# Row stores spread over the last stage, first maxima fetched by SyncE, and a first tile that begins without maxima

### What is the reference?

```python
x = x + conv3x3_int8(gn(x))          # L0
x = x + spectral_mix(gn(x))          # L1
x = x + dynamic_5x5(gn(x))           # L2
x = x + L3(gn(x))

def L3(x):                           # the last stage
    patches = unfold(x, K=3, stride=2)
    x1 = patches.max(axis=1)         # over the 32 channels: 9 planes ("maxima")
    x2 = patches.max(axis=2)         # over the rows of a patch
    x3 = patches.max(axis=3)         # over the columns of a patch
    y = relu(bn(conv_w @ concat(x1, x2, x3)))
    return mean(patches * y, over the 9 taps), laid out 2x2
```

### Which lines change?

Chunks 0, 1 and 2 are stored ahead of the pairs, after which chunks 3 to 7 are stored one each after the loads of pairs 1, 3, 5, 7 and 9. Each chunk has a semaphore of its own, and the plane loads wait for the chunk that they need. The planes of the second pair are loaded before chunks 1 and 2 are stored. SyncE, not ScalarE, issues the fetch of the first maxima. TensorE's first tile issues the four products without maxima for six groups, then waits for the maxima and adds the fifth product of each. SyncE's loop over the pairs and the first round of TensorE's loop are written out.

```diff
-                def load_next(j, p, planes=True):
-
-                    u8 = j * (2 * RP) + RP * (p + 1)
-                    if planes:
-                        hold(sp, s_fmax, b * NT + j * 4 + (2 * p + 2))
-                        load_planes(u8 + RP, p)
-                    hold(sp, s_pd, b * (9 * NT) + j * 36 + (18 * p + 18))
-                    load_maxima(sp, u8, (p + 1) % 2)
-                    load_pixels(u8, (p + 1) % 2)
-
-
-                for e in range(NCH):
-                    sp.wait_ge(s_gn3, b * NCH + (e + 1))
+                def store_rows(e):
+
+                    hold(sp, s_gn3, b * NCH + (e + 1))
                     r0 = 0 if e == 0 else 1 + CR * e
                     r1 = HO + 2 if e == NCH - 1 else 1 + CR * (e + 1)
-                    sp.dma_start(gn_dram[:, r0 * PW:r1 * PW], img[:, r0 * PW:r1 * PW]
-                                 ).then_inc(s_gn0 if e == 0 else s_gnd, 16)
-                    if e == 1:
-                        hold(sp, s_gn0, b * 16 + 16)
-                        load_planes(0, 0)
-                        load_pixels(0, 0)
-
+                    sp.dma_start(gn_dram[:, r0 * PW:r1 * PW], img[:, r0 * PW:r1 * PW]).then_inc(s_gnd[e], 16)
+
+                def load_next(i):
+
+                    p = i % 2
+                    if i < NPAIR - 2:
+                        if i % 2 == 0:
+                            hold(sp, s_gnd[i // 2 + 1], b * 16 + 16)
+                        hold(sp, s_fmax, b * NT + (2 * i + 2))
+                        load_planes(RP * (i + 2), p)
+                    hold(sp, s_pd, b * (9 * NT) + (18 * i + 18))
+                    load_maxima(sp, RP * (i + 1), (p + 1) % 2)
+                    load_pixels(RP * (i + 1), (p + 1) % 2)
+
+                store_rows(0)
+                hold(sp, s_gnd[0], b * 16 + 16)
+                load_planes(0, 0)
+                load_pixels(0, 0)
                 load_planes(RP, 1)
+                store_rows(1)
+                store_rows(2)
+                hold(sp, s_ones, b * 2 + 2)
                 hold(sp, s_mxd, b * 32 + 32)
-                hold(sp, s_gnd, b * (16 * (NCH - 1)) + 16 * (NCH - 1))
-                with sp.Fori(0, NPAIR // 2 - 1) as j:
-                    load_next(j, 0)
-                    load_next(j, 1)
-                load_next(NPAIR // 2 - 1, 0, planes=False)
+                load_maxima(sp, 0, 0)
+                for i in range(NPAIR - 1):
+                    load_next(i)
+                    if i % 2 == 1 and i // 2 + 3 < NCH:
+                        store_rows(i // 2 + 3)
...
+                terms = features(0, 0)
+                pe.wait_ge(s_pd, b * (9 * NT) + 18)
+                for n in range(6):
+                    product(n, n, terms, range(4))
+                pe.wait_ge(s_odd[0], b * (16 * NT // 4) + 16)
+                for n in range(6):
+                    product(n, n, terms, (4,)).then_inc(s_y3, 1)
+                for n in range(6, 9):
+                    pe.wait_ge(s_pd, b * (9 * NT) + (n + 13))
+                    product(n, n, terms, range(5)).then_inc(s_y3, 1)
+                for v in range(1, 4):
+                    tile(0, v)
+                with pe.Fori(1, NT // 4) as j:
...
                 for k in range(2):
-                    if k == 1:
-                        act.wait_ge(s_ones, b * 2 + 2)
-                        hold(act, s_mxd, b * 32 + 32)
-                        load_maxima(act, 0, 0)
                     shifted(0, 0, k)
                     high(0, 0, k, free=False)
                     side_high(0, 0, k)
```

More of the change, by code:

```diff
@@ L249, in build @@
         s_conv2, s_x3, s_edge = sem("s_conv2"), sem("s_x3"), sem("s_edge")
-        s_gn3, s_gnd = sem("s_gn3"), sem("s_gnd")
+        s_gn3 = sem("s_gn3")
+        s_gnd = [sem(f"s_gnd{e}") for e in range(NCH)]
         s_mxp, s_mxr, s_mxz, s_mxd = sem("s_mxp"), sem("s_mxr"), sem("s_mxz"), sem("s_mxd")
@@ L257, in build @@
         s_odd = [sem(f"s_odd{k}") for k in range(2)]
-        s_w5, s_parts, s_gn0, s_mxl = sem("s_w5"), sem("s_parts"), sem("s_gn0"), sem("s_mxl")
+        s_w5, s_parts, s_mxl = sem("s_w5"), sem("s_parts"), sem("s_mxl")
         s_half, s_fmax, s_two = sem("s_half"), sem("s_fmax"), sem("s_two")
@@ L532, in _ @@
                 mm.then_inc(s_mxp, 1)
-                with pe.Fori(0, NT // 4) as j:
-                    for v in range(4):
[L536 to L551, removed]
@@ new lines, in features @@
+                def features(j, v):
+                    p, k = divmod(v, 2)
+                    hi, lo = (t[k].rearrange("p (r w) -> p r w", w=PW)[:, 1:FR, 1:WO + 1] for t in (gh, gl))
+                    pe.wait_ge(s_gl, b * NT + j * 4 + (v + 1))
+                    pe.wait_ge(s_shh, b * (4 * NT) + j * 16 + (4 * v + 4))
+                    pe.wait_ge(s_shl, b * (2 * NT) + j * 8 + (2 * v + 2))
+                    return ((0, hi, P), (0, lo, P), (1, hi, P), (2, ys[k], P), (3, xs[p][k], 93))
@@ new lines, in product, with tile @@
+                def product(m, n, terms, parts):
+                    for i in parts:
+                        wt, ft, kr = terms[i]
+                        mm = T.matmul(bank(m % 6), w5[wt][0:kr, P * n:P * n + P], ft[0:kr], start=(i == 0), stop=(i == 4))
+                    return mm
+                def tile(j, v):
+                    terms = features(j, v)
+                    if v % 2 == 0:
+                        pe.wait_ge(s_odd[v // 2], b * (16 * NT // 4) + j * 16 + 16)
+                    for n in range(9):
+                        m = 9 * v + n
+                        pe.wait_ge(s_pd, b * (9 * NT) + j * 36 + (m + 13))
+                        product(m, n, terms, range(5)).then_inc(s_y3, 1)
@@ L554, in _ @@
+                for v in range(1, 4):
+                    tile(0, v)
+                with pe.Fori(1, NT // 4) as j:
+                    for v in range(4):
+                        tile(j, v)
         @block.scalar
```

### What did one profiled run look like?

One profiled execution on the slowest core, in us unless ns is written; L12 is line 12 of the kernel. 1 busy time (PEld: TensorE's weight loads), 2 busy tenths in 40 slices (PEclk: granted clock), 3 DMA queues, 4 the chain that ended last, 5 costly groups with the idle time before them and its releaser, 6 DMA issues.

```text
span 3397.2 us, 49036 instructions
## 1 busy us (share of the span) xinstructions
PE 2683.0 (79%) x12701; PEld 2086.3 (61%) x12701; DVE 2677.4 (79%) x3571; ACT 1817.6 (54%) x2351; POOL 1822.7 (54%) x1296
## 2 busy tenths in 40 slices
PE   0085698699989479599989469879998847959998
PEld 0044576577757358487764458657774645848776
DVE  8985887688875898588878588768888588858887
ACT  7652655566643455456645165556664445545664
POOL 2013172599940436199990317259994044619998
PEclk9997899899999789799999779989999978979999
DMA  6722002888850200778880200288884020078884
GB/s 254 251 60 87 7 0 69 237 195 195 191 146 13 81 1 0 224 182 195 194 221 16 93 1 0 80 235 192 195 191 139 21 73 0 0 225 191 192 195 118
DMA packets 117493, 421.31 MB, mean 124 GB/s; under 512 B 16821, under 2 KB 30949, under 8 KB 106634
## 3 DMA queue, kind: packets, MB, share of 16 engines
q1 hardware_dynamic: 96438, 376.17, 42.9%
q10 hardware_dynamic: 19332, 38.99, 3.3%
q0 software_dynamic: 1616, 4.90, 0.5%
HBM read 340.44 MB, written 75.26 MB: 122 GB/s over the span
## 4 chain that ended last, share of the span: by engine, by line
PE 62%; DVE 14%; issue 14%; DMA 3%; POOL 3%; ACT 2%; DVEq 1%; ACTq 1%; SPq 0%; POOLq 0%
PE psum L549 26%; PE psum L516 16%; PE psum L425 8%; PE psum L451 3%; PE psum L489 3%; POOL work L880 2%; PE psum L527 2%; PE psum L437 2%; DVE work L1077 2%; DVE small L920 2%; DVE small L921 1%; DMA workr<-mx_dram 1%; DVE work L1091 1%; DVE work L1282 1%; DVE work L1287 1%
## 5 line engine op out<-in xcount | busy, mean ns | idle before, releaser
L880 POOL TENSOR_TENSOR work<-work 128x512 f32<-128x512 f32 x960 | 1278.3, 1336 | 470.6 <-DVE work L1291 363.4
L549 PE MATMUL psum<-workr,w 128*128 128x512 f32 (+1 forms) x5760 | 1367.6, 398 | 125.4 <-DMA workr<-mx_dram 110.1
L549 PEld LDWEIGHTS psum<-workr,w 128*128 128x128 f32 (+1 forms) x5760 | 1090.5, 190 | 401.7 <-issue 111.0
L1282 DVE SCALAR_TENSOR_TENSOR work<-psum,work 128x512 f32<-128x512 f32 x1152 | 741.9, 681 | 71.8 <-PE psum L549 54.5
L516 PE MATMUL psum<-workr 128*128 128x512 f32 x2304 | 553.2, 403 | 21.6 <-DVE workr L1179 21.6
L854 POOL TENSOR_TENSOR work<-img 128x520 f32 (+1 forms) x256 | 387.8, 1547 | 288.2 <-DVE workr L1151 258.9
L516 PEld LDWEIGHTS psum<-workr 128*128 128x128 f32 x2304 | 441.3, 192 | 135.0 <-issue 24.9
L844 POOL TENSOR_TENSOR work<-work 128x1024 f32<-128x1024 f32 x40 | 112.5, 2843 | 500.1 <-DVE work L1066 495.9
L726 ACT CAST workr<-psum 128x650 fp32r<-128x650 f32 x128 | 90.2, 704 | 446.1 <-DVE psum L1258 239.2
L425 PE MATMUL psum<-work,taps 128*128 x1152 | 259.0, 388 | 55.1 <-DVE work L1024 55.1
L1255 DVE TENSOR_TENSOR psum<-psum,work 128x650 f32<-128x650 f32 x128 | 107.9, 843 | 236.6 <-ACT psum L719 236.5
(11 more groups left out here) (186 smaller groups left out, 3666.3 us busy)
## 6 DMA issues: line engine op xcount, KB each, us to landing
work<-gn_dram SPq DMA_DIRECT2D x256, 585.0 KB, 11.5
work<-gn_dram SPq DMA_DIRECT2D x256, 146.2 KB, 3.7
work<-gn_dram SPq DMA_DIRECT2D x128, 292.5 KB, 4.7
work<-in_x SPq DMA_DIRECT2D x16, 2048.0 KB, 7.1
img<-in_x SPq DMA_DIRECT2D x32, 1024.0 KB, 11.7
work<-in_mixw SPq DMA_DIRECT2D x64, 512.0 KB, 4.0
out_x<-work ACTq DMA_DIRECT2D x120, 256.0 KB, 5.9
gn_dram<-img SPq DMA_DIRECT2D x24, 1040.0 KB, 21.7
```

What stands on the lines that cost most here:

```text
L549: mm = T.matmul(bank(m % 6), w5[wt][0:kr, P * n:P * n + P], ft[0:kr], start=(i == 0), stop=(i == 4))
L880: G.tensor_tensor(acc_t[v], acc_t[v], pd_t[(9 * v + n) % 6], ALU.add).then_inc(s_acc, 1)
L1282: V.scalar_tensor_tensor(out=tile4(pd_t[m % 6]), in0=tile4(psum[:, m % 6, :]), scalar=0.0, in1=rv[:, q, y0:y0 + RT, x0:x0 + WO], op0=ALU.m ...
```

### How long did it take before?

| | us |
|---|---|
| median of 3 runs | 3399.25 (3398.79 to 3400.56) |
| profiled execution | 3398.91 |
| span of its profile | 3397.2 |
| TensorE busy | 2683.0 (79%) |
| VectorE busy | 2677.4 (79%) |
| ScalarE busy | 1817.6 (54%) |
| GpSimd busy | 1822.7 (54%) |
| chain that ended last: TensorE at L549 | 26% |

### Faster or slower?

Run time went down by 1.6%.

The changed kernel takes 3346.01 us (median of 4, 3345.45 to 3346.43) against 3399.9 us for the kernel before in the same rounds: the ratio is 0.9841, 95% interval 0.9827 to 0.9856.

A forecast was written before the change was run, and what follows sets the result against it. TensorE was taken to bound the last stage; 4 us (maxima store sooner) + 5.6 us (24 products) + about 2 us (cold clock) made 11.6 us per image, 46 us over four: 3353 us expected, within 3335 to 3375 us.

The forecast's parts named there:

- Where the gain would arise: Entry of the last stage: 110.1 of TensorE's 125.4 us idle, 27.5 us per image, end with the first fetch of maxima.
- first term: At each image's entry, the maxima store lands 4 us sooner and its fetch still needs 11 us.
- The 24 early products: TensorE's first tile: products without maxima are done before the maxima arrive, worth 5.6 us plus about 2 for the cold clock.
- TensorE bounds the pairs: Last stage: TensorE is always busy, a pair of row tiles takes about 21 us, and the change cannot shorten that.
- The risk of the spread stores: In the pairs, added queue should be hidden; at worst loads slip 4 us in five pairs, 20 us an image, 3433 us.

The follow-up runs named there:

- run 180: Not a label of a run: the kernel before and the changed kernel both issue 180 products in 43 us, that is two pairs, in the settled stretch.

### Why was the prediction right in its time and wrong in several of its steps?

**The main cause.** In each image the chain of GpSimd's additions takes nearly the same time whenever it starts, 347.0 us before and 345.7 us after, and the change starts it 12.2 us sooner relative to the store of maxima. It does that mostly by clearing the DMA engines before the first fetch of maxima. With all eight row stores up front again, ahead of the second pair's planes, and all else kept, the fetch took 11.37 us and the kernel 3378.7 us; with the stores spread but TensorE's first tile waiting for its maxima again, the fetch took 2.53 us and the kernel 3359.2 us; with the spread stores and the early start of the first tile, the kernel took 3346.0 us against 3399.9 us before.

**Where the gain would arise.** The forecast put it at the entry of the last stage, where TensorE idled for 27.5 us per image until the fetch. That held. At the four entries TensorE's wait fell from 110.1 to 50.1 us, 60.0 us less; 5.8 us came back as waits elsewhere in the stage, so that its idle time before these products fell from 125.4 to 71.2 us, by 54.2 us. That this is nearly the 53.9 us that the kernel gained says no more than that TensorE's busy time stayed the same (1367.6 and 1367.7 us).

**Size of the first term: wrong.** The forecast let the maxima store land 4 us sooner and its fetch still take 11 us, so that the maxima would come 4 us sooner. The store was only 0.8 us sooner (12.4 us from issue to the fetch, 13.2 before), since planes, pixels and rows still filled the DMA engines at 425 GB/s until about 608 us. The fetch was the part that shrank, from 10.98 us to 2.53 us where it can be read alone, in the kernel whose first tile waits for it. That makes some 9 us in place of 4, and that kernel gained 10.1 us per image. The 11 us had been waiting behind other transfers; its 108 KB never needed them. Before, the DMA share was 1.01 to 1.07 from 612 to 618 us, in the middle of that wait; after, it was 0.08 when the fetch was issued. The forecast took a duration measured under load as a property of the transfer, though its own argument was that the load would go.

**Who fetches.** With ScalarE fetching again the kernel took 3346.04 us, no difference. Before, the fetch stood in ScalarE's queue and the row stores in SyncE's, and it still took 10.98 us; with the stores up front and SyncE fetching it took 11.37 us. The Trainium skill, "DMA: Bandwidth & Descriptors", section "Issuing engines are not separate DMA queues", says that DMAs of all issuing engines run on the same 16 DMA engines and interleave there. Both runs agree with it.

**The 24 early products: wrong in size.** These are the four products without maxima of the first tile's first six groups. The forecast valued them at 5.6 us of work plus 2 us of cold clock, on top of the first term. They took 7.46 us from a cold start, measured in the kernel with the stores up front. As the fetch now lands inside that time, TensorE doesn't wait for it at all. But they give only 3.3 us per image on top of the spread stores (3359.2 to 3346.0 us, by four), as without it TensorE starts at the fetch's landing, only 5.3 us later than the early products do (14.8 us after the second maxima store in that kernel, 612.04 less 597.28, against 9.4 us). The two gains overlap: 21.0 us with the early products and without the spread, 40.5 us with the spread and without them, 53.6 us together, about 8 us less than their sum, since both shorten the same wait. In the sum of the forecast 4 and 7.6 us stood for what measured 10.1 and 3.3 us. That 11.6 us came near the 13.5 us measured is in part luck: the two errors are of opposite sign.

**TensorE bounds the pairs: wrong.** That was read from a stretch in the first 120 us of the stage, in which TensorE ran 352 products in 82 us, 185 in 43 us. Later both kernels run 180, with GpSimd busy for 39.6 us of 43. When one product in five was left out of 28 of 32 tiles, the kernel took 3346.66 us: TensorE idled in waits for VectorE, and GpSimd's additions spanned 345.0 us per image, against 345.7 us. The pace is that of the handoffs between GpSimd, ScalarE and VectorE, in which GpSimd's additions fill 39.5 of 43 us; that GpSimd alone sets it is read from the traces, and no run changed its work. So TensorE's lead counts only as far as GpSimd's first addition comes sooner: TensorE began 15.0 us sooner relative to the maxima store (9.4 against 24.4 us), and 13.5 us were measured. This error cost the forecast little, since the pace it took and the pace measured are near each other, 21.0 and 21.5 us per pair.

**The risk of the spread stores** didn't come true. DMA's share in the pairs rose from 0.82 to 0.90, pixel loads landed in 10.8 us (11.5 before) against a pair of 21.5 us, and the pairs kept their pace (180 products in 43 us). Here the forecast's reading was right.

### What carries over to other kernels?

Before a short transfer on the critical path is priced, look at the DMA share while it waits: here 11 us of "transfer" was 2.5 us on free engines, and what helps is to issue later what isn't needed yet. Then read who bounds a stage from its late, settled stretch and not from its first 120 us, and measure an entry by the start of the engine that has the least slack afterwards. Two cures for one wait don't add up.

### What was not expected of the hardware?

The first fetch of maxima took nearly the same time on a queue that didn't hold the backlog (10.98 us, ScalarE's) as on the one that did (11.37 us, SyncE's), and 2.53 us when the DMA engines were free. And TensorE's granted clock fell back in a short pause: in the kernel with the row stores up front and the first tile begun early it was 0.94 at 610 to 614 us, TensorE then waited 7.6 us for the fetch, and the clock was 0.50 (1.2 of 2.4 GHz) at 618 to 626 us:

```profile
610.00:614.00 4.00, 4.00 (x17) 3.20 (x17) 0.94 (x2) 3.73 (x6) 0.00 (x0) 0.94 1.02 423
...
618.00:622.00 4.00, 0.00 (x0) 0.00 (x0) 0.00 (x0) 0.30 (x1) 0.00 (x0) 0.50 1.05 227
622.00:626.00 4.00, 3.88 (x9) 3.11 (x10) 2.95 (x5) 1.10 (x2) 0.24 (x1) 0.50 1.03 239
```

So the products done early didn't keep the clock up over this wait; still, that kernel was 21.0 us faster than the kernel before. Not tried was which half of the new order frees the DMA engines, the second pair's planes ahead of chunks 1 and 2 or the five stores that leave. Nor was the kernel before run with SyncE fetching alone: that the fetching engine is worth nothing was measured only with the stores spread.
